# Degree-ordered rows and one closing block in a four-stage graph network

## The diff under test

x is gathered once, in the block prepare, into the second graph's degree order (in the first stage a copy in node order stays for the projection), the first attention's result is gathered into that order, and everything after it keeps it. The output is scattered to its rows at the end, tile by tile. combine_and_project does the sum of expert results, the norm and the projection by groups of five tiles in one block, beside the gathers; it writes the projection straight into the own rows and scatters it to the table. The last attention leaves its result on the chip. finish takes the residual, norm, gates and both softmaxes by groups of five tiles, each a group ahead of the products of the shared and expert layers, in one block with the weight loads.

```diff
                     step(dve.tensor_reduce(deg[:, :], counts[:, :, :].rearrange("p c t -> p t c"), AX.X, ALU.add))
+                    step(dve.tensor_scalar(deg[:, 0:NT - 1], deg[:, 0:NT - 1], 1.0, None, ALU.max))
+                    step(dve.tensor_scalar(deg[0:N_NODES - (NT - 1) * P, NT - 1:NT], deg[0:N_NODES - (NT - 1) * P, NT - 1:NT], 1.0, None, ALU.max))
...
-def prepare(nc, c, x_in, x, loads, late, cleared_first, fills):
+def prepare(nc, c, x_in, x, order, out_row, x_ordered, loads, late, cleared_first, fills):
...
+                dve.tensor_copy(row_f[:, 0, :], order[:, :]).then_inc(row_known, 1)
...
+                dve.tensor_tensor(row_f[:, 0, :], row_f[:, 0, :], row_f[:, 1, :], ALU.add).then_inc(row_known, 1)
+                dve.tensor_copy(out_row[:, :], row_f[:, 0, :]).then_inc(row_known, 1)
...
+            @block.gpsimd
+            def _(pool):
+                pool.wait_ge(row_known, 4)
+                pool.wait_ge(cleared, 1)
+                for t in range(NT):
+                    n = P if t < full else rest
+                    pool.indirect_dma_start(out=x_ordered[0:n, t, :], out_offset=None, in_=x_in,
+                                            in_offset=bass.IndirectOffsetOnAxis(ap=out_row[0:n, t:t + 1], axis=0)).then_inc(taken, 16)
+                pool.wait_ge(taken, 16 * NT)
...
-def combine(nc, c, r, y_rows, x):
+def combine_and_project(nc, c, r, order, y_rows, x, w_exts, vectors, h_out, h_rows):
...
             @block.gpsimd
             def _(pool):
-                for t in range(NT):
-                    for k in range(2):
-                        pool.indirect_dma_start(out=ys[:, k, t, :], out_offset=None, in_=y_rows,
-                                                in_offset=bass.IndirectOffsetOnAxis(ap=r.slot[:, k, t:t + 1], axis=0)).then_inc(arrived[t // GROUP], 16)
+                def scatter(j):
+                    for t in range(GROUP * j, GROUP * (j + 1)):
+                        pool.wait_ge(taken, t + 1)
+                        pool.indirect_dma_start(out=h_rows, out_offset=bass.IndirectOffsetOnAxis(ap=order[:, t:t + 1], axis=0),
+                                                in_=h_out[:, t, :], in_offset=None).then_inc(stored, 16)
+                for j in range(groups):
+                    for t in range(GROUP * j, GROUP * (j + 1)):
+                        for k in range(2):
+                            pool.indirect_dma_start(out=ys[:, k, t, :], out_offset=None, in_=y_rows,
+                                                    in_offset=bass.IndirectOffsetOnAxis(ap=r.slot[:, k, t:t + 1], axis=0)).then_inc(arrived[j], 16)
+                    if j >= 2:
+                        scatter(j - 2)
+                for j in (groups - 2, groups - 1):
+                    scatter(j)
+                pool.wait_ge(stored, 16 * NT)
...
             def _(dve):
+                for i in range(n):
+                    dve.wait_ge(w_turned, i + 1)
+                    dve.tensor_copy(w_t[:, i, :, :, :], w_turn[:, i, :, :, :]).then_inc(w_copied, 1)
+                dve.wait_ge(w_mult, 1)
+                for i in range(n):
+                    dve.tensor_copy(w_exts[i][:, :, D:GW], w_prod[:, i, :, :]).then_inc(extended, 1)
+                for j in range(groups):
                     dve.wait_ge(arrived[j], 32 * GROUP)
                     for k in range(2):
                         for t in range(GROUP * j, GROUP * (j + 1)):
                             dve.scalar_tensor_tensor(x[:, t, :], ys[:, k, t, :], r.weight[:, k, t:t + 1], x[:, t, :],
                                                      ALU.mult, ALU.add).then_inc(added, 1)
                         dve.wait_ge(added, GROUP * (2 * j + k + 1))
+                    for t in range(GROUP * j, GROUP * (j + 1)):
+                        dve.bn_stats(stats[:, t, :], x[:, t, :]).then_inc(counted, 1)
+                    dve.wait_ge(counted, GROUP * (j + 1))
+                    for t in range(GROUP * j, GROUP * (j + 1)):
+                        dve.bn_aggr(mean[:, t, :], stats[:, t, :]).then_inc(averaged, 1)
+                    dve.wait_ge(rooted, j + 1)
+                    dve.reciprocal(inv[:, of(j)], std[:, of(j)]).then_inc(inverted, 1)
+                    dve.wait_ge(inverted, j + 1)
+                    for t in range(GROUP * j, GROUP * (j + 1)):
+                        if t >= GROUP:
+                            dve.wait_ge(turned, t - GROUP + 1)
+                        normalise(dve, rows[:, t % GROUP, :], x, mean, inv, t).then_inc(normed, 1)
+            @block.scalar
+            def _(act):
+                def copy_tile(t):
+                    act.wait_ge(turned, t + 1)
+                    if t >= 2:
+                        act.wait_ge(multiplied, t - 1)
+                    act.activation(a_t[:, t % 2, :, :].rearrange("p h n -> p (h n)"), turn[:, t % 2, 0:D], ACT.Copy).then_inc(copied, 1)
+                def take_tile(t):
+                    act.wait_ge(multiplied, t + 1)
+                    act.activation(h_out[:, t, :], prod[:, t % 2, 0:GW], ACT.Copy).then_inc(taken, 1)
+                for j in range(groups):
+                    act.wait_ge(averaged, GROUP * (j + 1))
+                    act.activation(std[:, of(j)], mean[:, of(j), 1], ACT.Sqrt, bias=c.eps[:, 0:1]).then_inc(rooted, 1)
+                    for t in range(GROUP * j, GROUP * (j + 1)):
+                        copy_tile(t)
+                        if t > GROUP * j:
+                            take_tile(t - 1)
+                    take_tile(GROUP * (j + 1) - 1)
+            @block.tensor
+            def _(pe):
+                for i in range(n):
+                    for k in range(KC):
+                        for f in range(KC):
+                            last = pe.transpose(w_turn[:, i, f, k, :], w_exts[i][:, k, f * P:(f + 1) * P], c.ident[:, :])
+                    last.then_inc(w_turned, 1)
+                for i in range(n):
+                    pe.wait_ge(w_copied, i + 1)
+                    for k in range(KC):
+                        for f in range(KC):
+                            last = pe.matmul(w_prod[:, i, k, :], w_t[:, i, f, k, :], vectors[i][:, f, :], start=(f == 0), stop=(f == KC - 1))
+                last.then_inc(w_mult, 1)
+                def turn_tile(t):
+                    pe.wait_ge(normed, t + 1)
+                    if t >= 2:
+                        pe.wait_ge(copied, t - 1)
+                    for h in range(KC):
+                        last = pe.transpose(turn[:, t % 2, h * P:(h + 1) * P], rows[:, t % GROUP, h * P:(h + 1) * P], c.ident[:, :])
+                    last.then_inc(turned, 1)
+                def multiply(t):
+                    pe.wait_ge(copied, t + 1)
+                    if t >= 2:
+                        pe.wait_ge(taken, t - 1)
+                    for h in range(KC):
+                        last = pe.matmul(prod[:, t % 2, 0:GW], a_t[:, t % 2, h, :], w_exts[0][:, h, :], start=(h == 0), stop=(h == KC - 1))
+                    last.then_inc(multiplied, 1)
+                pe.wait_ge(extended, n)
+                for t in range(NT):
+                    turn_tile(t)
+                    if t % GROUP:
+                        multiply(t - 1)
+                    if t % GROUP == GROUP - 1:
+                        multiply(t)
...
-def gat_weights(nc, c, w_exts, vectors):
...
-def shared_and_experts(nc, c, norm, x, w5, w, out):
-    with Mem(nc, "f2") as m:
+def finish(nc, c, x, own, gw, gb, w, out, out_row):
...
+        stats, mean = m.sb("stats", [P, NT, 6]), m.sb("mean", [P, NT, 2])
+        std, inv = m.sb("std", [P, NT]), m.sb("inv", [P, NT])
+        rows = m.sb("rows", [P, GROUP, D])
+        x_t = m.sb("x_t", [P, 2, GROUP, KC, P])
...
             def _(pool):
@@ -1646,109 +1674,260 @@
                 pool.wait_ge(built, 2)
                 pool.affine_select(out=pair[:, :, :], in_=pair[:, :, :], compare_op=ALU.is_ge, fill=0.0, base=EH2 - 1,
                                    pattern=[[-P, E2 // 2], [-1, P]], channel_multiplier=EH2).then_inc(built, 1)
+                for t in range(NT):
+                    n = P if t < NT - 1 else N_NODES - (NT - 1) * P
+                    pool.wait_ge(added, t + 1)
+                    pool.indirect_dma_start(out=out, out_offset=bass.IndirectOffsetOnAxis(ap=out_row[0:n, t:t + 1], axis=0),
+                                            in_=x[0:n, t, :], in_offset=None).then_inc(written, 16)
+                pool.wait_ge(written, 16 * NT)
...
             @block.tensor
             def _(pe):
+                def turn_rows(k, i):
+                    pe.wait_ge(normed, GROUP * k + TURNS[i][-1] + 1)
+                    if k + i > 0:
+                        pe.wait_ge(copied, len(TURNS) * k + i)
+                    if i == 0 and k > 0:
+                        pe.wait_ge(taken, k)
+                    for a, j in enumerate(TURNS[i]):
+                        for h in range(KC):
```

(275 more changed lines are left out.)

201 lines of the change are left out of this document (56 added, 145 removed).

## The program it belongs to

```python
# x: 3125 x 256 fp32; src, dst: 53125 edges
x = x + attention_over_edges(layernorm(x), src, dst)            # 8 heads, then @ Wo + bo
x = x + moe(layernorm(x))                                       # 8 experts, hidden 1024, top 2, gelu
# 4-head graph attention over (src -> dst) and self loops, two layers
h = gelu(gat(layernorm(x), W0, a_src0, a_dst0, b0))             # h_in @ W; alpha_s, alpha_d; softmax over
x = x + gelu(gat(h, W1, a_src1, a_dst1, b1))                    # the edges of each dst; weighted sum
xn = layernorm(x)
shared = relu(relu(xn @ sW1 + sb1) @ sW2 + sb2) @ sW3 + sb3     # 256 -> 256 -> 128 -> 256
all_out[e] = relu(relu(xn @ eW1[e] + eb1[e]) @ eW2[e] + eb2[e]) @ eW3[e] + eb3[e]   # 4 experts, 128, 64
topv, topi = top_k(softmax(xn @ gW + gb), 2); topw = softmax(topv)
x = x + shared + sum_k topw[k] * all_out[topi[k]]
```

## The kernel as it stood

| what | value |
|---|---|
| time, median of 3 | 4282.81 us |
| the profiled execution's own time | 4284.48 us |
| its span | 4282.8 us |
| TensorE matmul busy | 2708.3 us (63%) |
| VectorE busy | 2323.2 us (54%) |
| GpSimd busy | 1850.5 us (43%) |
| ScalarE busy | 1464.7 us (34%) |
| mean granted TensorE clock | 0.775 |

### One profiled run, no edit

How to read it: one execution, slowest core, us unless ns; L and a number is a source line. 1 busy time by engine, 2 the same in 40 slices (tenths; PEclk the granted TensorE clock), 3 DMA queues, 4 the chain that set the end, 5 groups by cost and what they waited for, 6 DMA issues and landing times. The chain is left out here.

```text
span 4282.8 us, 66251 instructions
## 1 busy us (share of the span) xinstructions
PE 2708.3 (63%) x14981; PEld 1915.3 (45%) x14982; DVE 2323.2 (54%) x6655; ACT 1464.7 (34%) x4419; POOL 1850.5 (43%) x1885
## 2 busy tenths in 40 slices
PE   7678858856355555367999235555554555554479
PEld 4552446214233333256999223333333333343467
DVE  8679966964587787562111234444444444445321
ACT  0359324951577777312444011111102111111134
POOL 1010010000777777401222537777774777776100
PEclk9799769988676776667999567778776777876589
DMA  0640046023677676402221224434442444444100
GB/s 10 166 109 0 3 114 161 0 69 107 173 194 194 194 199 189 132 32 70 89 81 56 69 75 100 101 101 100 101 96 64 101 100 101 100 100 81 56 26 18
DMA packets 269352, 410.57 MB, mean 96 GB/s; under 512 B 98662, under 2 KB 192711, under 8 KB 269173
## 3 DMA queue, kind: packets, MB, share of 16 engines
q0 software_dynamic: 98256, 295.59, 26.2%
q1 hardware_dynamic: 169320, 112.70, 10.4%
q10 hardware_dynamic: 1728, 1.72, 0.1%
HBM read 369.84 MB, written 40.02 MB: 96 GB/s over the span
## 5 line engine op out<-in xcount | busy, mean ns | idle before, releaser
L1103 PE MATMUL gt_part<-gt_wv,all_ident 128*128 128x260 f32 x1920 | 734.7, 549 | 651.6 <-DVE gt_wv L1006 651.6
L923 POOL DMA_INDIRECT gt_rows<-h_rows,gt_idx x960 | 1004.4, 1046 | 314.4 <-issue 300.1
L1103 PEld LDWEIGHTS gt_part<-gt_wv,all_ident 128*128 128x128 f32 x1920 | 502.1, 274 | 884.2 <-DVE gt_wv L1006 782.0
L1103 PE MATMUL att_part<-att_wv,all_ident 128*128 128x264 f32 x960 | 380.6, 564 | 337.7 <-ACT att_wv L1085 175.3
L923 POOL DMA_INDIRECT att_rows<-kv_rows,att_idx x480 | 510.8, 1064 | 148.6 <-issue 147.1
L1080 ACT ACTIVATE gt_wv<-gt_score 128x20 f32<-128x20 f32 x240 | 57.1, 238 | 1219.5 <-DVE gt_score L1000 1219.5
L1103 PEld LDWEIGHTS att_part<-att_wv,all_ident 128*128 128x128 f32 x960 | 254.3, 277 | 463.9 <-DVE att_wv L1006 311.0
L1085 ACT ACTIVATE att_wv<-att_rows,att_wv 128x32 f32<-128x32 f32 x1920 | 419.9, 308 | 3.9
L979 DVE TENSOR_TENSOR gt_prod<-gt_rows,gat_own 128x16 f32<-128x16 f32 x240 | 42.2, 176 | 579.0 <-SPq L901 555.7
L1006 DVE TENSOR_TENSOR gt_wv<-gt_rows,gt_wv 128x1024 f32<-128x1024 f32 x240 | 292.3, 1218 | 0.5 <-ACT gt_wv L1080 0.5
L1428 PE MATMUL ex_up<-ex_xe,ex_w 128*128 128x128 f32 x1760 | 207.7, 277 | 12.5 <-DVE ex_xe L1392 12.5
(11 more groups left out here) (454 smaller groups left out, 5238.9 us busy)
## 6 DMA issues: line engine op xcount, KB each, us to landing
ex_w<-in_W SPq DMA_DIRECT2D x16, 1024.0 KB
gt_rows<-h_rows,gt_idx POOLq DMA_INDIRECT x960, 2.8
ixbs_parts_bc<-key_parts_s SPq DMA_DIRECT2D x14, 1024.0 KB
ixbs_parts_bc<-key_parts_s SPq DMA_DIRECT2D x28, 512.0 KB, 6.8
ixbd_parts_bc<-key_parts_d SPq DMA_DIRECT2D x14, 1024.0 KB
ixbd_parts_bc<-key_parts_d SPq DMA_DIRECT2D x28, 512.0 KB
att_rows<-kv_rows,att_idx POOLq DMA_INDIRECT x480
y_rows<-ex_y POOLq DMA_DIRECT2D x55, 128.0 KB
```

Of the source, the lines that this page charges most:

```text
L923: pool.indirect_dma_start(out=rows[:, k, r, :], out_offset=None, in_=table, in_offset=bass.IndirectOffsetOnAxis(ap=idx[:, k, r:r + 1], axi ...
L1103: last = pe.matmul(part[:, k, 0:h * av], c.ident[:, :], wv[:, k, r, :, :].rearrange("p h f -> p (h f)"), start=(r == 0), stop=(r == ROUNDS ...
```

## Timing with the edit

Change in run time: -3.5%.

The changed kernel took 4140.6 us, median of 8 runs (4133.45 to 4160.16), against 4292.57 us (4280.04 to 4298.28) of the kernel before in the same comparison. The ratio is 0.9653, 95% interval 0.9634 to 0.9671. The profiled execution took 4132.96 us, its span is 4131.3 us, with a mean granted TensorE clock of 0.782.

What follows compares the result with a forecast made beforehand. Two chains of blocks, not a busy engine, were taken to bound the time where the change acts; the closing product loop was bound by TensorE. 4283 - 61 - 104 + 15 + 3 + 8 = 4144 us, range 4115 to 4172.

Steps and rivals of the forecast that it cites:

- stretch after the experts: First gather of expert results to first gather of the next attention: 170 us falls to about 109, so 61 us less.
- wait ahead of the first product: End of last gelu to first product of the closing layers: 129 us falls to an estimated 25, so 104 less.
- gate products and waits in the loop: Closing loop of products, bound by TensorE: gate products add 25 x 0.6 = 15 us, waits at group bounds 3.
- costs ahead of the experts: 25 gathers of x in the loading block and five gathers ahead of the output projection: 8 us more together.
- later attentions: The attentions keep their gathers and were taken as unchanged.
- The strongest way to the other side: Closing loop's waits keep TensorE's clock at its lower level: 180 us more, 4324 us; slower by over 0.5% had chance 0.02.

## Looking back

### Why the prediction was right, and where its terms were off

**The direction and the size.** The forecast was 4144 us; 4140.6 us was measured. The direction and the mechanism were right, but that the two numbers lie only 3.4 us apart is in part luck. The forecast took 139 us off the 4283 us of three runs; in the comparison the kernel before took 4292.6 us, and the fall was 152 us. The terms of the sum, in us of the two profiles:

| term | forecast | measured |
|---|---|---|
| stretch after the experts | -61 | -57.1 |
| wait ahead of the first product | -104 | -113.8 |
| gate products and waits in the loop | +18 | -0.7 |
| costs ahead of the experts | +8 | +21.1 |
| later attentions | 0 | -1.0 |
| sum | -139 | -151.5 |

The main cause of the outcome is that two rows of blocks, each waiting for the one before, became one block each, in an order of rows that needs fewer transfers. Both parts were shown by taking them apart again. With the closing stages in blocks of their own, but in the new order, the kernel took 4225.1 us: from the last gelu to the end it then had 281.8 us, against 202.9 in the changed kernel and 317.3 in the kernel before. So the overlap of norm, gates, softmaxes and weight loads with one another and with the products is 78.9 us, the largest single share, and the scatter and reload that the order saves are 35.5 us. With the stages after the experts in blocks of their own the kernel took 4173.6 us, and that stretch 139.5 us against 113.2 and 170.2: 26.3 us are the overlap, and 30.7 us the order, by which the 25 gathers of own rows fell away. Together that is 105.2 us for overlap and 66.2 us for the order, and the order paid 17.4 us back ahead of the experts: 7.4 us in the loading block and 10.0 us ahead of the output projection.

**The stretch after the experts** was put at 109 us, from 75 transfers at 1.28 us, landing and set-up. It measured 113.2 us, so 57 us were saved and not 61. The issue of the transfers took 96.7 us as forecast; what was short is the start behind them, 16.5 us where 13 had been counted: the state set-up took its 8.4 us, but landing and block start took 8.1 us and not 5. That GpSimd alone sets the pace there was right: the projection held it up only once beyond its usual 0.30 us, and then it was 0.45 us.

**The wait ahead of the first product** was put at 25 us, an estimate without terms, and measured 15.6, so 114 us fell away and not 104. It took all preparation of the first group as ahead of the products. Only residual, norm, transposes and gate products are. The softmaxes end 20.6 us after the gelu, beside the first layer of the first tile, and cost TensorE 0.57 us. The weight loads, issued in the same block, held up no product that the trace shows.

**The gate products in the loop** were put at 0.6 us a tile, 15 us, and 3 us of waits; this is the term that was furthest off. They take 2.13 us for five tiles, 0.43 us a tile, and only 20 of the 25 tiles have them in the loop, so they cost 8.5 us; the first group's lie ahead of it, in the stretch that the 25 us above were to cover, and so were counted twice. No wait shows. And yet the stretch from the first product to the end became 0.7 us shorter, not 18 us longer. What the forecast had missed is that the loop's other products became cheaper. The second layer of the shared network went from 0.64 to 0.45 us and the bias product from 0.62 to 0.43 us, 0.38 us a tile, and the transposes of five tiles took 1.39 us in place of 5 x 0.37. In the first two cases the number of weight rows changes less at that point than it did: the second layer, with 128 rows, now follows a transpose with 128 rows and not the pair product with 4, and the bias product with 5 rows follows the pair product with 4 and not a transpose with 128. In tiles where transposes stand ahead of the bias product it takes 0.62 us again, and in the run with the closing stages in blocks of their own, which has the loop of the kernel before, the two take 0.64 and 0.62 us. That the order of the products sets these times is shown; that the row count is the reason is a reading of the traces, and no run tried it by itself. The last group has nothing to prepare, and its tiles cost 6.39 us. The output leaves by an indirect scatter, and from the last addition to the end are 9.0 us where it was 6.9.

**The costs ahead of the experts** were put at 8 us, for 25 gathers of x and five of the attention's result, and measured 21.1 us. This is the one term that cost much more than forecast, and it was hidden by the two errors above, which went the other way. Two sizes were wrong. First, the gathers of x were priced by their issue. That took 32.0 us as forecast, but the DMA engines, already 56% busy in the middle 20 us of the loading block, are 97% busy there with the gathers. A gather lands after 5.7 us (median) and not 2.8, the block's own loads are issued 4.1 us later, and the block is 7.4 us longer. Which of the two ended it was not tried apart. With the gathers moved beside the q, k, v projection it fell from 37.8 to 29.7 us, and the projection grew by 0.8. Second, the five gathers ahead of the output projection were put at 6.4 us in place of one load, and the stretch grew by 10.0 us (13.4 us before and 23.4 after, from the last scatter to the first transpose). The first gather took 7.04 us, since VectorE was adding the output bias to all of x, 6.82 us, at the same time. With that addition cut into five, the first gather took 0.99 us, and the first transpose came 7.9 us after it and not 13.9; the whole time did not show this gain. The rest of the 21 us is 3.7 us. Of it 2.4 us stand ahead of the loading block, where the change adds a few small steps; that place came at 927.95 to 933.03 us in the five profiles with the new code, so 2.4 us can't be told from chance.

The Trainium skill, page "SBUF — State Buffer", section "Who interferes with whom", says that VectorE and GpSimd share one pair of SBUF ports, locked for a whole instruction, and that a VectorE instruction with two SBUF inputs blocks a GpSimd instruction that reads SBUF. The traces agree for an indirect transfer whose indices lie in SBUF: 7.04 us beside 6.82, 2.12 beside 1.49, 2.06 beside 1.46, 0.95 alone. The same section infers that such an addition does not hold up descriptor generation; there the measurement differs. Beside norm statistics, which read one input (1842.27 to 1844.00 us in the changed kernel), a gather kept its 0.95 us. A single long VectorE operation with one input was not tried.

**The strongest way to the other side** was a loop at TensorE's lower clock, 180 us more. The granted clock was 1.00 from 3953 us to the end of the products, and the first layer took 2.68 us. Only ahead of that was it lower: 0.50 from 3930 to 3940 us and 0.64 from 3940 to 3950 us, where the first group's gate products took 4.43 us and not 2.13. In other runs it fell inside the loop too, as the last section shows.

### What to carry to other kernels

Where a profile shows a row of blocks in which each engine waits for the block before, price each block by its own end, and ask what of the first group must precede the consumer: that part alone stays. A new order of rows is worth what it saves in scatters, reloads and gathers, and has to be paid where it is made; price that payment by when its last transfer lands, which a block with a high DMA share delays, and not by issue time alone. Before an indirect transfer is put at the start of a block, look which long VectorE operation starts with it.

### What the runs showed that was not expected

TensorE's granted clock can fall right behind a burst of narrow products. In the run with the block after the experts taken apart, whose closing loop is the same code, the first layer after each group's gate products (twenty products of 4 columns in the trace) took longer. From its chain:

```profile
3993.36 2.68 PE f_p L1773 x24
4002.87 4.09 PE f_p L1773 x24
4010.99 2.68 PE f_p L1773 x24
```

and its stretches of busy time:

```profile
3997.00:4017.00 20.00, 20.00 (x141) 17.42 (x140) 6.75 (x38) 8.97 (x28) 1.94 (x2) 0.91 0.05 14
4017.00:4057.00 40.00, 40.00 (x297) 35.33 (x296) 15.74 (x79) 19.95 (x61) 5.82 (x6) 0.96 0.05 18
```

TensorE was busy all the time, and yet the mean granted clock was 0.91 and 0.96 in these stretches. As the clock has two levels, 2.4 and 1.2 GHz, it was at the lower one for about 2 x 0.09 x 20 = 3.6 us of the first. This came after all four bursts there (4.09 to 4.15 us for the first layer), after two of four in the run with the bias added by groups (4.20 and 4.22 us, against 2.78), and after none in the changed kernel's profile and in that of the run with the gathers of x moved. From the first addition of the loop to the last were 175.8, 172.6, 169.3 and 169.4 us. So loops of the same code differ by up to 6.5 us between these profiles. The fall came behind 6 of the 16 bursts in the loops. Why it comes behind some and not behind others, and whether the narrow products are its cause, is open.

Also, stages bound by gathers are not steady. The two later attentions with the projection between them, identical code, took 1374.6 to 1385.5 us from the first gather to the last in five profiles. Differences of 5 us can't be read from whole times here, only from the stretch that was changed.
